# Softmax of the float attentions: the scores less their maximum turned ahead of the exponential, sums from a ones column, 32x32 block turns on VectorE

## What was changed

In the float attentions the exponential moves behind the turn. In chunks 0 and 2 one VectorE instruction ("shift") adds the negated maximum to the scores on their way from PSUM to SBUF; in chunks 1 and 3 ScalarE does it per head ("slide"). TensorE turns the result, and one wide exponential on ScalarE per chunk reads the turned scores and writes what the product with the values takes. The sums come from a ones column of the values in all float attentions. At the end of each half VectorE alone turns the product in 32x32 blocks ("back"), inverts the sums, multiplies ("share") and turns 32x32 blocks again ("attend"). In attention 1 the weights of the mask are applied after the exponential, by GpSimd in chunks 0 to 2 ("tint") and by VectorE in chunk 3 ("tone"). The scaling at the end of the quantised attentions ("average") moves from VectorE to ScalarE. SCHEDULE is another list of 806 steps instead of 864, without the 14 warming products. It is left out of the diff below, with the declarations.

```diff
@@ -29,12 +29,15 @@
 HALVES = 2
 
 STATS, GUARD = 6, 3
+SLID = [1, 3]
+WEIGHED_LATE = [3]
 SUMS = DH
 WEIGHED = (0, 1, 2)
 SCALE = DH ** -0.5
 MAGIC = 1.5 * 2.0 ** 23
 MASKED = -1.0e30
 MAX_FLOOR = 1.0e29
+NO_FLOOR = 3.0e38
 RMS_EPS, LAYER_EPS = 1e-6, 1e-5
 
 F32 = mybir.dt.float32
@@ -82,10 +85,9 @@
         self.guard = {"batch": (1e-30, ALU.max), "weights": (1e-9, ALU.add)}.get(mask)
 
         self.weighted = mask == "weights"
-        self.summed = not self.quantised and not self.weighted
-
-    def taken_by_act(self, c):
-        return self.summed
+
+    def slid(self, c):
+        return not self.quantised and c in SLID
 
 
 class FeedForward:
@@ -156,15 +158,12 @@
         return ("score0 score1 max0 clamp0 exp0 max1 clamp1 exp1 invert0 scale0 weigh0 max2 clamp2 exp2 invert1 scale1 weigh1 "
                 "round0 flip0 max3 clamp3 exp3 evac0 invert2 scale2 weigh2 round1 flip1 values0 evac1 invert3 press3 round2 flip2 "
                 "values1 evac2 round3 flip3 values2 evac3 values3").split()
-    stages = ("mask1 mask3 mask0 mask2 score0 score1 max0 clamp0 exp0 max1 clamp1 exp1 flip0 max2 clamp2 evac0 exp2 "
-              "flip1 max3 clamp3 values0 evac1 exp3 flip2 values1 evac2 flip3 values2 evac3 values3").split()
-    left_out = {None: ["mask0", "mask1", "mask2", "mask3", "clamp0", "clamp1", "clamp2", "clamp3"], "batch": ["mask1", "mask2", "mask3"]}.get(p.mask, [])
-    stages = [stage for stage in stages if stage not in left_out]
-    if p.summed:
-        stages = [stage.replace("evac", "first") for stage in stages]
-        for c in range(NC):
-            stages.insert(stages.index("exp%d" % c) + 1, "total%d" % c)
-    return stages
+    stages = ("mask1 mask3 mask0 mask2 score0 score1 max0 shift0 max1 clamp1 slide1 flip0 max2 shift2 exp0 flip1 max3 clamp3 slide3 tint0 values0 exp1 tint1 "
+              "flip2 values1 exp2 flip3 tint2 values2 exp3 scale3 values3").split()
+    left_out = {None: ["mask0", "mask1", "mask2", "mask3", "clamp1", "clamp3"], "batch": ["mask1", "mask2", "mask3"]}.get(p.mask, [])
+    if not p.weighted:
+        left_out = left_out + ["tint0", "tint1", "tint2", "scale3"]
+    return [stage.replace("scale3", "tone3") for stage in stages if stage not in left_out]
 
 
 def round_of_statistics(kind, rms):
@@ -172,8 +171,8 @@
 
 
 
-NUMBERED = ["mask", "score", "max", "clamp", "exp", "invert", "scale", "weigh", "press", "round", "flip", "first", "evac", "values", "q", "q_keep", "q_widen", "k_keep", "gate",
-            "denom", "inv_denom", "lift", "back", "share", "total", "spread", "spin", "spin_keep", "settle", "up", "gelu", "mix", "down"]
+NUMBERED = ["mask", "score", "max", "clamp", "exp", "invert", "scale", "weigh", "press", "round", "flip", "evac", "values", "q", "q_keep", "q_widen", "k_keep", "gate",
+            "denom", "inv_denom", "back", "share", "attend", "shift", "slide", "tint", "tone", "up", "gelu", "mix", "down"]
 
...
@@ -184,9 +183,7 @@
 def settling(p):
 
     guard = ["denom"] if p.guard else []
-    if p.summed:
-        return [step + half for half in "01" for step in guard + ["inv_denom", "spread", "spin", "spin_keep", "settle"]]
-    return [step + half for half in "01" for step in ["lift", "back"] + guard + ["inv_denom", "share"]] + ["attend", "att_keep"]
+    return [step + half for half in "01" for step in ["back"] + guard + ["inv_denom", "share", "attend"]]
 
 
...
@@ -302,9 +295,10 @@
 
 FLOAT = [a.index for a in ATTENTIONS if not a.quantised]
 QUANTISED = [a.index for a in ATTENTIONS if a.quantised]
-SUMMED = [a.index for a in ATTENTIONS if a.summed]
 GUARDED = [a.index for a in ATTENTIONS if a.guard]
-CLAMPED = [a.index for a in ATTENTIONS if a.mask or a.quantised]
...
@@ -438,7 +424,7 @@
             return whole
 
         def v_pairs_of(a, b):
-            return v_pairs[b][:, a.index % 2, :, :, :] if a.quantised else v_summed[b][:, :, :, :]
+            return v_pairs[b][:, a.index % 2, :, :, :]
 
         def v_of_member(a, b, m):
...
@@ -492,7 +475,7 @@
 
         def pv_tokens(b, half):
 
-            return bank(b, 2 * half)[:, D:2 * D].rearrange("p (n e) -> p n e", e=STRIP)
+            return heads_out[b][:, half, :].rearrange("p (n e) -> p n e", e=STRIP)
 
         def softmax_sums(b, half):
...
@@ -500,9 +483,9 @@
         def half_slice(half):
             return slice(half * H // HALVES, (half + 1) * H // HALVES)
 
-        def attT_out(a, b, half):
-
-            return bank(b, 0)[:, half * S:(half + 1) * S] if a.quantised else bank(b, 2 * half)[:, 0:S]
+        def attT_out(b, half):
+
+            return bank(b, 0)[:, half * S:(half + 1) * S]
 
         def up_bank(f, b, g):
...
@@ -650,15 +632,17 @@
                 pe.wait_ge(weights_loaded[a.index] if t > 0 else keys_loaded, 16)
                 if t == 0:
                     pe.wait_ge(ctx_turned[b], 1)
-                elif a.kv == "ctx" and ATTENTIONS[a.index - 1].summed:
-
-                    pe.wait_ge(inv_kept[b], HALVES * (SUMMED.index(a.index - 1) + 1))
+                elif a.kv == "ctx" and a.index - 1 in FLOAT:
+
+                    pe.wait_ge(exp_done[b], NC * (a.index - 1) + 2)
                 source_ready(a, b)
                 features(lambda mt: k_out(b)[:, mt * S:(mt + 1) * S], a, 1, source(a, b), range(KT)).then_inc(k_mm[b], 1)
 
             def values_of_tokens(t, c, b):
                 a = PASSES[t]
                 pe.wait_ge(weights_loaded[a.index] if t > 0 else values_loaded, 16)
+                if a.kv == "ctx" and a.index - 1 in FLOAT:
+                    pe.wait_ge(exp_done[b], NC * a.index)
                 source_ready(a, b)
                 for kt in range(KT):
...
@@ -735,8 +719,10 @@
                 a = PASSES[t]
                 if a.quantised:
                     pe.wait_ge(rounded[b], NC * QUANTISED.index(a.index) + c + 1)
+                elif a.slid(c):
+                    pe.wait_ge(slid_down[b], SLIDDEN.index((a.index, c)) + 1)
                 else:
-                    pe.wait_ge(exp_done[b], NC * a.index + c + 1)
+                    pe.wait_ge(shifted[b], SHIFTED.index((a.index, c)) + 1)
                 dst, src, one = ((heads_of_q(b, c), prob_q[b], ident_b) if a.quantised
                                  else (heads_of(chunk_bank(b, c)), prob[b], ident))
                 for j in range(CH):
@@ -745,52 +731,32 @@
 
             def values(t, c, b):
                 a = PASSES[t]
-                if a.taken_by_act(c):
-                    pe.wait_ge(probT_by_act[b], taken_before(a, c, True) + 1)
+                if a.quantised:
+                    pe.wait_ge(probT_taken[b], NC * QUANTISED.index(a.index) + c + 1)
+                elif not a.weighted:
+                    pe.wait_ge(exp_done[b], NC * a.index + c + 1)
+                elif c in WEIGHED_LATE:
+                    pe.wait_ge(toned[b], WEIGHED_LATE.index(c) + 1)
                 else:
-                    pe.wait_ge(probT_by_dve[b], taken_before(a, c, False) + 1)
+                    pe.wait_ge(tinted[b], c + 1)
                 if c == 0:
                     pe.wait_ge(v_ready[b], a.index + 1)
                 for slot in range(c * CH, (c + 1) * CH):
                     h = head_at(slot)
                     j = slot % CH
-                    if a.weighted:
+                    if not a.quantised:
                         last = pe.matmul(pv(b, c // 2)[j * STRIP:(j + 1) * STRIP, c % 2 * S:(c % 2 + 1) * S],
                                          v_float[b][:, h, :], probT[b][:, slot, :], start=True, stop=True)
                     else:
                         half, m = c // HC, c % HC
-                        last = pe.matmul(attT_out(a, b, half)[j * STRIP:(j + 1) * STRIP, :], v_pairs_of(a, b)[:, half, j, m * STRIP:(m + 1) * STRIP],
-                                         (probT_q if a.quantised else probT)[b][:, slot, :], start=(m == 0), stop=(m == HC - 1))
+                        last = pe.matmul(attT_out(b, half)[j * STRIP:(j + 1) * STRIP, :], v_pairs_of(a, b)[:, half, j, m * STRIP:(m + 1) * STRIP],
+                                         probT_q[b][:, slot, :], start=(m == 0), stop=(m == HC - 1))
                 last.then_inc(pv_done[b], 1)
 
-            def spin(t, half, b):
-
-                a = PASSES[t]
-                f = HALVES * SUMMED.index(a.index) + half
-                pe.wait_ge(inv_spread[b], f + 1)
-                if half:
-                    pe.wait_ge(inv_kept[b], f)
-                pe.transpose(bank(b, 1)[:, half * S:(half + 1) * S], inv_wide[b][:, half, :], ident[:, :]).then_inc(inv_tp[b], 1)
-
-            def back(t, half, b):
-
-                a = PASSES[t]
-                pe.wait_ge(lifted[b], half + 1)
-                for c in range(2):
-                    last = pe.transpose(bank(b, 2 * half)[:, D + c * P:D + (c + 1) * P], heads_out[b][:, half, c * S:(c + 1) * S], ident[:, :])
-                last.then_inc(backed[b], 1)
-
-            def attend(t, c, b):
-                a = PASSES[t]
```

(168 more changed lines are left out.)

## The computation

```python
# attention 0 (mask per batch of keys, nan_to_num), 4 (no mask), 5 (mask of pairs)
scores = einsum('bhqd,bhkd->bhqk', Q, K) * scale
scores = where(mask, scores, -inf)
out = einsum('bhqk,bhkd->bhqd', softmax(scores), V) @ Wo      # + bias
# attention 1: the mask also weighs the exponentials
m = max(scores, axis=-1)
e = exp(scores - m) * mask
probs = e / (sum(e, axis=-1) + 1e-09)
# attentions 2 and 3: fq(softmax(sim)) @ fq(v), fq rounds to 8 bits
# after 3: x = a * gelu(g) @ w2 + b2 + x; after 5: x = x + gelu(q @ w1 + b1) @ w2 + b2
```

## The kernel as it stood

| | |
|---|---|
| time, median of 3 runs | 190.76 us (189.92 to 190.80) |
| profiled execution, span of the slowest core (core 5) | 196.1 us |
| spans of cores 0 to 3, and of all 8 | 185.2 to 188.0 us; 181.8 to 196.1 us |
| mean granted TensorE clock, cores 0 to 3; cores 4 and 5 | 0.963 to 0.964; 0.889 |
| busy on core 5: TensorE, VectorE, ScalarE, GpSimd | 169.6, 135.4, 117.4, 39.9 us |
| chain that ended last, by engine | TensorE 66%, VectorE 13%, ScalarE 10%, DMA 4% |

### Its profile

One profiled execution on the slowest core, in us unless ns is written; L12 is line 12 of the kernel. 1 busy time (PEld: TensorE's weight loads), 2 busy tenths in 40 slices (PEclk: granted clock), 3 DMA queues, 4 the chain that ended last, 5 costly groups with the idle time before them and its releaser, 6 DMA issues.

```text
span 196.1 us, 3784 instructions; the slowest of 8 cores (181.8 to 196.1 us)
## 1 busy us (share of the span) xinstructions
PE 169.6 (86%) x1319; PEld 127.0 (65%) x1319; DVE 135.4 (69%) x428; ACT 117.4 (60%) x394; POOL 39.9 (20%) x66
## 2 busy tenths in 40 slices
PE   2598999999878379659779989999989999999994
PEld 1285676665446236436569968898666676679893
DVE  6269998699877698897975775628377678963100
ACT  0413995289316999668469902792677248984140
POOL 7111002210132235316034211100403110022100
PEclk9999999999999976996999888888888888888888
DMA  5729663359926194000000000000000000000000
GB/s 99 206 93 290 196 187 94 142 158 298 308 114 184 48 312 136 0 0 0 3 3 3 0 0 0 3 2 0 0 3 0 0 2 3 0 3 0 0 27 27
DMA packets 7306, 14.44 MB, mean 74 GB/s; under 512 B 1016, under 2 KB 5624, under 8 KB 6904
## 3 DMA queue, kind: packets, MB, share of 16 engines
q1 hardware_dynamic: 6704, 13.85, 23.5%
q10 hardware_dynamic: 584, 0.36, 0.8%
HBM read 13.95 MB, written 0.26 MB: 72 GB/s over the span
## 4 chain that ended last, share of the span: by engine, by line
PE 66%; DVE 13%; ACT 10%; DMA 4%; issue 3%; POOL 1%; ACTq 0%; DVEq 0%
PE ps L812 13%; PE ps L631 10%; PE ps L827 9%; PE ps L795 7%; PE ps L743 6%; PE ps L728 5%; ACT prob L929 5%; PE ps L664 4%; PE ps L762 4%; DMA weights<-in_attention_weights 4%; PE ps L678 2%; ACT prob L932 2%; DVE neg_max_raw L1159 2%; DVE probT L1210 2%; PE ps L711 2%
## 5 line engine op out<-in xcount | busy, mean ns | idle before, releaser
L932 ACT ACTIVATE prob<-ps,neg_max 128x128 f32<-128x128 f32 x128 | 35.0, 410 | 2.4 <-DVE neg_max L1170 1.2
L929 ACT ACTIVATE prob<-ps,neg_max,d_score 128x128 f32<-128x128 f32 x64 | 28.4, 480 | 6.0 <-DVE neg_max L1168 5.8
L1159 DVE TENSOR_REDUCE neg_max_raw<-ps 128x4 f32<-128x512 f32 x40 | 26.3, 681 | 3.0 <-PE ps L728 2.9
L812 PE MATMUL ps<-hT,w 128*128 128x128 f32 x192 | 25.8, 301 | 0.6 <-ACT hT L905 0.6
L812 PEld LDWEIGHTS ps<-hT,w 128*128 128x128 f32 x192 | 25.3, 216 | 1.4 <-issue 1.3
L1334 POOL TENSOR_TENSOR rstd<-moments,power 128x1 f32<-128x1 f32 x14 | 7.8, 558 | 65.2 <-DVE moments L1067 65.2
L631 PE MATMUL ps<-hT,weights 128*128 128x128 f32 x128 | 19.1, 298 | 1.9 <-DVE hT L1142 1.3
L743 PE MATMUL ps<-ident,prob 128*128 128x128 f32 x128 | 20.3, 296 | 0.4 <-ACT prob L932 0.4
L631 PEld LDWEIGHTS ps<-hT,weights 128*128 128x128 f32 x128 | 17.3, 207 | 4.6 <-issue 4.1
L743 PEld LDWEIGHTS ps<-ident,prob 128*128 128x128 f32 x128 | 15.3, 148 | 4.6 <-ACT prob L932 2.1
L827 PE MATMUL ps<-w,prob 128*128 128x256 f32 x64 | 17.8, 438 | 0.0
(11 more groups left out here) (134 smaller groups left out, 279.1 us busy)
## 6 DMA issues: line engine op xcount, KB each, us to landing
weights<-in_attention_weights SPq DMA_DIRECT2D x5, 768.0 KB, 9.0
w<-in_L_xattn_ff_w SPq DMA_DIRECT2D x1, 2048.0 KB, 12.2
w<-in_L_xattn_w SPq DMA_DIRECT2D x2, 1024.0 KB, 10.9
rvec<-in_row_constants SPq DMA_DIRECT2D x1, 1664.0 KB, 9.8
weights<-in_attention_weights SPq DMA_DIRECT2D x48, 32.0 KB
w<-in_L_xattn_ff_w SPq DMA_DIRECT2D x1, 1024.0 KB, 16.8
weights<-in_attention_weights SPq DMA_DIRECT2D x2, 256.0 KB, 7.4
prob<-in_ctx SPq DMA_DIRECT2D x2, 128.0 KB, 5.0
```

The source lines that it names most:

```text
L812: last = pe.matmul(dst[:, j * S:(j + 1) * S], w1[f.index][:, kt, c0:c0 + P], hT[b][:, kt, :], start=(kt == 0), stop=(kt == KT - 1))
L929: last = act.activation(prob[b][:, h, :], src, ACT.Exp, bias=bias, scale=d_score[:, i:i + 1], accum_out=sums[b][:, h:h + 1])
L932: last = act.activation(prob[b][:, h, :], src, ACT.Exp, bias=bias)
L1159: dve.tensor_reduce(dst[b][:, hs], heads_of(chunk_bank(b, c)), AX_X, ALU.max, negate=True).then_inc(done[b], 1)
```

## Forecast, written ahead of the run

The prediction took TensorE to set the pace where the change acts. It summed 6.4 us of removed TensorE work and 1 us of ScalarE relief against 2 us of serial chain and 1.5 us of clock loss: 187.0 us, range 181.0 to 192.5.

## On the chip

Change in run time: +4.2%.

The changed kernel takes 198.16 us (median of 4 runs, 196.86 to 199.06), the kernel before 190.34 us beside it (189.47 to 190.80): a ratio of 1.042 with a 95% interval of 1.035 to 1.049. It is slower, and the time lies above the range of the prediction (181.0 to 192.5 us).

The account below looks back on a forecast made before the run.

Parts of the forecast that it names:

- the sum: Whole kernel: -6.4 - 1 + 2 + 1.5, about -4 us, so 187 us; it holds no GpSimd term.
- The warming products: Quantised stage: loss of its six churn products put at 1.5 us; nothing counted for the 14 products' 6.4 us.
- the strongest way to a slower kernel: Quantised stage and start: longer lower clock, serial VectorE chains showing as TensorE waits, about 194 us; slower given 0.20.
- The TensorE work removed: Turns of spread inverse (3.9 us), weighted attention (1.5) and its output (about 1) removed: 6.4 us, counted in full.
- The premise that TensorE sets the pace: Where the change acts, TensorE was taken as limit: 42.3 us of work in 45 in the last two attentions' stage.
- VectorE comes out even: VectorE drops 24 sums, 16 us; 16 wide subtractions and 32 block turns were estimated as equal to that.
- The serial chain at the end of an attention: VectorE's turn, inverse, product, turn before the output product: about 1 us longer per attention, mostly covered, put at 2 us.
- ScalarE's relief: Four 419 ns exponentials fewer per chunk in 16 of 32 chunks, about 27 us; credited 1 us of TensorE's waits.

## Afterwards

### Why the prediction was wrong

The prediction was 187 us, a gain of 4 us; the kernel went from 190.3 to 198.2 us, 4.2% slower. The main cause that the runs show is the multiplication with the mask weights in attention 1, 6 products of it now on GpSimd beside a busy VectorE. The changed kernel without these multiplications was 2.3% slower than before instead of 4.2%, and with the warming products put back, leaving them out took it from 195.52 to 191.84 us, from 3.7% to 1.8%: they cost about 1.9% each time, 3.5 us of the 7.8. The kernel before did this work too, as 8 products of 685 ns on VectorE, so this is their whole price in the changed kernel.

The other 2.3% is the loss of the 14 warming products together with the new order of steps and the new softmax, and the runs do not divide it in one way. Taken out of the kernel before, and nothing else, the warming products cost 1.8% (191.74 against 188.16 us). Put back into the changed kernel they gave 0.5%, with the mask weights and without them, which is within the intervals; the changed kernel with the warming products back and without the mask weights was still 1.8% slower than before. Depending on the kernel in which one counts, the warming products are thus 0.5 to 1.8 of the 4.2%, and the new order and softmax 1.8 to 0.5.

- **The products on GpSimd were not in the sum: the step that failed most.** The prediction counted TensorE, ScalarE and VectorE and gave no term to the six GpSimd products of 1266 ns in attention 1. They stretch VectorE: a clamp of 4 columns that takes 0.16 us alone took 2.17 us beside a product and a memset. In attention 1 VectorE is the busiest engine (23.1 us busy in 26.2 on core 0 of the changed kernel), so the stage gets longer. With products of the same size whose result nobody reads the stage took 24.1 us (median of the cores); without any 20.8; with the real ones 25.4. So most of it is there without any wait for the products; the rest is the waiting and the two products on VectorE. Part of it may go by way of TensorE's granted clock, which is 0.92 in this stage on core 0 with the products and 0.99 without; no run holds the clock still. Windows of core 0 over this stage, with the real products, then without:

```profile
36.90:63.10 26.20, 18.04 (x164) 11.14 (x162) 23.07 (x55) 10.10 (x29) 12.30 (x13) 0.92 0.62 201
```

```profile
35.70:56.40 20.70, 15.78 (x163) 10.55 (x162) 17.84 (x54) 10.10 (x29) 4.83 (x7) 0.99 0.65 211
```

- **The warming products were mis-sized.** The prediction put their loss at 1.5 us; out of the kernel before they cost 3.4 us, and put back into the changed kernel they gave about 1 us. It looked at the six products in the quantised attentions alone. Without the 14, and nothing else changed, the granted clock of the quantised stage fell from 0.90 to 0.84 on core 0 and its length grew from 62.1 to 63.7 us; the median core lost 2.4 us over the whole kernel and the slowest core, which sets the time, 3.5 us. The prediction had named a longer stretch at half clock, in the quantised stage and at the start, as the strongest way to a slower kernel (194 us). It came in the quantised stage (13.7 us at half clock before, 24.8 us after) and in attention 1, not at the start, and together with the products that it had not seen.
- **The TensorE work removed did not come out as time.** The prediction took off 6.4 us in full. 24 turns and 14 warming products, 12.7 us by their rows before, are gone, yet TensorE's busy time on core 3 fell by 1.0 us only (158.2 to 157.2), as what is left ran at a lower clock. Attentions 4 and 5 fell from 38.4 to 36.8 us at full clock, with 8 turns fewer; no run takes the turns alone. In attention 1 12 turns (back and out again) went away, and TensorE was busy 20.6 us of 22.4 before and 18.0 of 26.2 after (core 0). The premise that TensorE sets the pace was read from the stage of the last attentions and carried to one where, after the change, VectorE is the busiest.
- **"VectorE comes out even" missed by 6 us.** The sums that it drops are 24 of 670 ns, 16 us; the subtractions (16 of 696 ns, 11.1 us) and the block turns (6.8 and 4.4 us) are 22.3 us. Its busy time on core 3 rose from 135.2 to 143.2 us.
- **The serial chain at the end of an attention** was put at 2 us. On core 3 TensorE waits 5.2 us for the last block turns of the changed kernel, 3.1 of them once in attention 1; without the mask weights that one wait is 3.4 us, so it does not come from them. Before, it waited 1.9 us at these places. How much of the 3.3 us more is lost in time no run shows.
- **ScalarE's relief** was put at 27 us of work, 64 exponentials of 419 ns. Their durations overlap: 52 of them with this mean made up 14.4 us of busy time, not 22. The busy time fell by 16 us (116.9 to 100.9 on core 3), and no stage shows a gain by it.

Open: the quantised attentions, whose instructions the change hardly touches, take 65.7 us against 63.7 in the kernel before without warming. TensorE's wait for the rounding pass on VectorE shows where: 8.2 us on core 3 after the change, 0.8 before, 2.0 in the kernel before without warming, 5.6 with the warming products put back. Putting back the old order of these steps made that wait 2.4 us and the stretched VectorE instructions short again, and still the stage took 72.6 us; so neither is shown to be the cause of the 2 us. Attention 0 takes 0.6 to 1.5 us longer in all variants of the changed kernel, and the first feed-forward block 0.8 to 0.9 us, for which no run gives a cause.

### What to carry to other kernels

Before work goes to GpSimd because it is idle, look at what VectorE does beside it: the price is paid by VectorE's small instructions, and in a stage where VectorE is the busiest engine it shows in the time: 3.3 us here, with nobody waiting for the products. Products that nobody reads are part of the design where TensorE waits; take their price from a run that removes them alone, and do not carry it to another order of steps (1.8% in one kernel here, 0.5% in the other). Read which engine sets the pace stage by stage, for a gain measured in one stage says nothing on the next.

### What the runs showed of the hardware

- One VectorE instruction of 4 columns was held for 2.17 us across two GpSimd instructions in a row, a product of 1.27 us and a memset of 0.95 us, against 0.16 us alone. While three GpSimd products ran in a row from 49.45 to 53.17 us, two additions of the guard to 8 columns took 1.21 and 0.64 us against 0.17 alone, and the block turn from PSUM between them 0.40 us, no longer than elsewhere.
- Taking 14 products whose results nobody reads out of a kernel of 188 us took the time at half clock from 13.7 to 20.6 us (median of 8 cores).
- The addition of the broadcast negated maximum to 512 columns in PSUM took 696 ns on VectorE, 16 ns more than the maximum over the same columns (680 ns). A turn in 32x32 blocks took 431 ns for 256 columns from PSUM and 292 ns for 128 columns from SBUF.
- The GpSimd product took 1266 ns where it worked in place on the exponentials, and 1041 ns where it read the weights twice and wrote elsewhere.
